# A three-layer block on eight cores: the causal mask taken from TensorE products to a GpSimd select, and GpSimd's bias additions placed between attention pairs

### What does this kernel compute?

```python
x = x + holo_attention(layernorm(x), Wk, Wv, Wo, gate, freqs)   # cumulative sums, no softmax
x = x + layernorm(x) @ sign(weight).T
x = x + attn_b(layernorm(x), ...)
x = x + layernorm(x) @ sign(weight).T

def attn_b(x, Wq, bq, Wk, bk, Wv, bv, Wo, bo):     # 16 heads of 64
    Q, K, V = heads(x @ Wq.T + bq), heads(x @ Wk.T + bk), heads(x @ Wv.T + bv)
    wei = einsum('bhqd,bhkd->bhqk', Q, K) / sqrt(64)
    wei = where(tril(ones((t, t))), wei, -inf)
    out = einsum('bhqk,bhkd->bhqd', softmax(wei), V)
    return merge(out) @ Wo.T + bo
```

### Which lines change?

The two mask products of a diagonal unit go. In their place GpSimd clears, in the first 128 columns of both heads' exponentials, the elements above the diagonal (`affine_select`, in place), and `av` of a diagonal unit waits for that select and no longer for the exponential alone. GpSimd's other work in the second phase (the bias additions `bo_add` to the stream and the square roots of the layer norm) stood in one run of its own; now it is put into the same walk over the units: an addition after each pair of chunk 0, further ones in the first two pairs of chunks 2 and 3, and the roots in the units whose pieces call for them.

```diff
+            def mask(n):
+
+                pb = PB[:, (n % 4) * 1024:(n % 4) * 1024 + 1024].rearrange(
+                    "p (h q) -> p h q", h=2)[:, :, 0:128]
+                g.wait_ge(a_exp, n + 1)
+                g.affine_select(pb, pb, [[0, 2], [1, 128]], ALU.is_ge, 0.0, base=0,
+                                channel_multiplier=-1).then_inc(p_sel, 1)
+
+            def root(c, t):
+                g.wait_ge(v_mv, c * 4 + t + 1)
+                chained(g.tensor_scalar(RS4[:, t:t + 1], MV4[:, 2 * t + 1:2 * t + 2], 1e-5,
+                                        None, ALU.add))
+                g.tensor_tensor(RS4[:, t:t + 1], RS4[:, t:t + 1], NHALF[:, 0:1], ALU.pow
+                                ).then_inc(p_r4, 1)
+
-            for c in range(2):
-                for t in range(4):
-                    bo_add(c, t)
-            for c in range(NCH):
-                for t in range(4):
...
-                if c < 2:
-                    for t in range(4):
-                        bo_add(c + 2, t)
+            for n in range(NU):
+                c, p, kt = unit(n)
+                if kt >= 4 * c:
+                    mask(n)
+                for m in e_at(n):
+                    if m % 20 < 8 and m % 2 == 1:
+                        root(m // 20, (m % 20) // 2)
+                if c == 0 and kt == 3:
+                    bo_add(p // 4, p % 4)
+                if c >= 2 and p in (0, 1) and kt in (0, 2):
+                    bo_add(c, 2 * p + kt // 2)
+            for t in range(4):
+                root(3, t)
...
-                                    start=True, stop=not diag, tile_position=(r0, 0))
-                if diag:
-                    for h in range(2):
-                        ins = t_.matmul(ps[:, h * 512:h * 512 + 128], IDENTB[:], MASKB[:],
-                                        start=False, stop=True)
+                                    start=True, stop=True, tile_position=(r0, 0))
...
             def av(n):
                 c, p, kt = unit(n)
-                t_.wait_ge(a_exp, n + 1)
+                if kt >= 4 * c:
+                    t_.wait_ge(p_sel, 4 * (c * 8 + p) + kt - 4 * c + 1)
+                else:
+                    t_.wait_ge(a_exp, n + 1)
```

More of the change, by code:

```diff
@@ L225, in build_program @@
         t_s, t_av, t_e = sem("t_s"), sem("t_av"), sem("t_e")
+        p_sel = sem("p_sel")
         p_ln = (sem("p_ln1"), sem("p_ln2"), sem("p_ln3"))
```

### Where does the old version spend its time?

One profiled execution on the slowest core, in us unless ns is written; L12 is line 12 of the kernel. 1 busy time (PEld: TensorE's weight loads), 2 busy tenths in 40 slices (PEclk: granted clock), 3 DMA queues, 4 the chain that ended last, 5 costly groups with the idle time before them and its releaser, 6 DMA issues.

```text
span 1151.3 us, 14959 instructions; the slowest of 8 cores (1143.6 to 1151.3 us)
## 1 busy us (share of the span) xinstructions
PE 865.3 (75%) x4271; PEld 358.9 (31%) x4352; DVE 585.5 (51%) x958; ACT 633.1 (55%) x901; POOL 147.3 (13%) x226
## 2 busy tenths in 40 slices
PE   0545378789778897799846656788798889988886
PEld 0212133334333443344412222333232323323233
DVE  5477677875877677786410043453343233322244
ACT  7746533375344734444401356567777787787720
POOL 2201121121130221200100230002100110000000
PEclk9866789999898898899977856999999999999989
DMA  9999996545244341435397730002100120000001
GB/s 244 197 132 111 223 235 125 181 138 183 110 145 166 118 148 65 138 129 192 146 298 263 238 138 15 10 30 105 46 5 29 65 83 2 1 19 20 19 19 73
DMA packets 42686, 132.39 MB, mean 115 GB/s; under 512 B 3952, under 2 KB 18288, under 8 KB 39152
## 3 DMA queue, kind: packets, MB, share of 16 engines
q1 hardware_dynamic: 34288, 116.76, 30.7%
q0 software_dynamic: 8320, 14.68, 10.5%
HBM read 112.55 MB, written 44.04 MB: 136 GB/s over the span
## 4 chain that ended last, share of the span: by engine, by line
PE 50%; issue 13%; ACT 13%; DVE 12%; DMA 5%; SPq 3%; POOL 2%; ACTq 1%; DVEq 0%; POOLq 0%
PE PJB L644 10%; PE PTR L491 8%; PE PJA L491 6%; PE PKV L484 5%; PE PJB L491 5%; PE PJA L484 4%; PE PKV L622 3%; PE PJA L622 3%; PE PJB L484 3%; DMA RING<-woa_s 2%; ACT R L1126 2%; DVE R L737 2%; DVE RING L869 2%; SPq L315 2%; DVE RING L870 2%
## 5 line engine op out<-in xcount | busy, mean ns | idle before, releaser
L644 PE MATMUL PJB<-R 128*128 128x512 bf16 (+3 forms) x612 | 178.4, 372 | 44.3 <-DVE RING L870 41.7
L484 PE MATMUL PKV<-R 128*128 128x512 bf16 x506 | 131.3, 417 | 37.3 <-DVE R L715 31.9
L1126 ACT ACTIVATE R<-PKV 128x1024 bf16<-128x1024 f32 x128 | 130.7, 1021 | 19.9 <-PE PKV L622 15.5
L1126 ACT ACTIVATE R<-PJA 128x1024 bf16<-128x1024 f32 x96 | 98.4, 1025 | 56.3 <-PE PJA L622 56.3
L491 PE MATMUL PJA<-RING,XN 128*128 128x512 bf16 x242 | 72.9, 464 | 51.2 <-ACT XN L979 48.7
L622 PE MATMUL PKV<-R 64*128 64x512 bf16 (+1 forms) x320 | 62.7, 384 | 37.4 <-ACT R L1126 34.1
L499 PE MATMUL PTR<-IDENTB,LNB 128*128 128x128 bf16 x512 | 42.4, 242 | 62.1 <-DVE LNB L785 58.1
L1012 ACT ACTIVATE R<-PKV,CNT 128x512 f32<-128x512 f32 x32 | 21.8, 682 | 121.2 <-PE PKV L484 121.2
L484 PEld LDWEIGHTS PKV<-R 128*128 128x128 bf16 x512 | 53.5, 106 | 110.6 <-issue 62.0
L484 PE MATMUL PJA<-XN,RING 128*128 128x512 bf16 x247 | 61.4, 400 | 27.6 <-DVE R L816 26.7
L644 PEld LDWEIGHTS PJB<-R 128*128 128x128 bf16 x640 | 44.2, 102 | 88.3 <-issue 88.2
(11 more groups left out here) (116 smaller groups left out, 1398.6 us busy)
## 6 DMA issues: line engine op xcount, KB each, us to landing
RING<-wsg_s SPq DMA_DIRECT2D x5, 2048.0 KB, 10.2
X<-x SPq DMA_DIRECT2D x16, 512.0 KB, 10.8
RING<-woa_s SPq DMA_DIRECT2D x4, 2048.0 KB, 10.4
RING<-wvb_s SPq DMA_DIRECT2D x4, 2048.0 KB, 10.4
RING<-wq_s SPq DMA_DIRECT2D x4, 2048.0 KB, 9.3
x_s<-X SPq DMA_DIRECT2D x16, 512.0 KB, 3.3
RING<-wkb_s SPq DMA_DIRECT2D x4, 2048.0 KB, 11.3
X<-x_s SPq DMA_DIRECT2D x16, 512.0 KB, 5.3
```

The source lines that it names most:

```text
L484: ins = t_.matmul(out, w[:, i * 1024 + c0:i * 1024 + c0 + 128], src[:, i * 512:i * 512 + 512], start=(i == 0), stop=(i == 7))
L644: ins = t_.matmul(PO2[h][:, q0:512], VS[:, va + h * 64:va + h * 64 + 128], pb[:, h * 512:h * 512 + nq], start=(kt == 0), stop=(kt == 4 * c ...
L1126: s_.activation(pb, ps[:], AF.Exp, scale=0.125).then_inc(a_exp, 1)
```

### How fast was the old version?

| | before |
|---|---|
| time, median of 3 runs | 1156.57 us (1152.69 to 1183.51) |
| profiled execution, its time | 1152.9 us |
| its span, slowest core | 1151.3 us |
| PE busy in the span | 865.3 us (75%) |
| PEld (weight loads) busy | 358.9 us (31%) |
| DVE busy | 585.5 us (51%) |
| ACT busy | 633.1 us (55%) |
| POOL busy | 147.3 us (13%) |
| PE busy from 850 to 950 us of the span | 86.84 us of 100 |
| ACT busy there | 79.11 us |
| POOL busy there | 11.43 us |

### Did it help?

The kernel now needs 1.1% more time.

The changed kernel takes 1167.06 us (median of 4 runs, 1165.0 to 1168.89) beside 1154.92 us for the kernel before in the same set of runs: a ratio of 1.0111, 95% interval 1.008 to 1.0142. It is slower by about 1.1%, or 12 us by the medians; the forecast was 1146 us with a range up to 1166. The ratio leaves out one slow run of the kernel before, at 1183.51 us. The span of the profiled execution grew from 1151.3 to 1165.4 us.

What follows compares the result with a forecast made beforehand. The prediction took TensorE to set the pace, with ScalarE close behind. It summed 16 us gained less 6 us given back, some 10 us, to 1146 us, with a range of 1130 to 1166 us.

Steps and rivals of the forecast that it cites:

- Gain from the removed products: Second phase, diagonal units: removing 256 mask products that delay exponentials gains 0.4 to 0.6 us a pair, 13 to 19 us.
- Length of a select: GpSimd, diagonal units: one select over a quarter of an addition's elements, one operand, takes 0.4 to 0.7 us.
- What the selects give back: Between exponential and av: the select about uses up 0.5 us of slack; perhaps 0.1 to 0.3 us a pair, 3 to 10 us.
- In chunk 0 little is lost: Chunk 0: a pair of about 7 us has room for four selects and an addition of 2.4 us.
- The strongest way to the other side: Diagonal: selects over 1 us make GpSimd the limit, TensorE waits; 25 to 30 us lost, about 1182 us; over 2% slower 0.08.

### Why was the prediction wrong?

**The main cause of the measured 12 us: the selects, for which TensorE waits in its fixed order, cost 23 us, more than twice what the mask products had cost.** Without products and selects (diagonal blocks unmasked) the kernel takes 1146.18 us, 0.9912 of before; with the selects 1.0111. Products kept beside the selects give 1.0135, and products kept without selects, so that only the order of GpSimd's instructions is new, give 1.0001: neither the products' absence nor that order by itself makes the kernel slower.

The prediction added up a gain and a loss, and mis-sized both, the loss by far. Nor do the two simply add: with the products kept the selects cost 15.5 us and not 23, and beside the selects taking the products out brought only some 3 us, inside the noise. The traces show where the overlap lies: TensorE's waits for selects are 15.0 us without the products and 7.3 us with them.

- *Gain from the removed products, forecast 13 to 19 us: too large.* Measured without selects it is 10.2 us (8 to 12 by the interval). In single pairs with the same granted clock before and after it is, for example, 0.32 us (7.22 to 6.90 in chunk 0), 0.43 us (11.61 to 11.18, chunk 1), 0.4 us (15.55 to 15.15, chunk 2) and 0.32 us (19.1 to 18.78, chunk 3), where 0.4 to 0.6 us was forecast. The idea was right: only the part that delayed an exponential counts, not the 36 us that 234 of them were busy.

- *Length of a select, forecast 0.4 to 0.7 us: right,* 452 ns.

- *What the selects give back, forecast 3 to 10 us: the step that failed, 23 us measured.* The forecast counted one loss, a steady 0.1 to 0.3 us a pair, and put two others at nothing.

  The steady loss was sized about right. A select that finds GpSimd free comes between exponential and `av` in 0.69 us instead of the 0.48 us that lay there before. TensorE waits 0.2 to 0.6 us at it, and as it works in fixed order the scores behind that `av` wait too, and with them the next exponential. In pairs at the full granted clock with and without selects that is 0.62 us (11.18 to 11.80) in chunk 1, 0.02 to 0.30 us (mean 0.17) in chunk 2 and 0.03 to 0.30 us (mean 0.23) in chunk 3. Over eight pairs of each of these chunks this makes some 8 us, an estimate from these pairs, inside the 3 to 10.

  Of the two losses that it left out, one is shown outright: the roots of the layer norm. The prediction checked GpSimd's queue for the bias additions, and not for the roots, which now stand in the same queue as the selects. A root waits for VectorE's variance; three of the sixteen fall among diagonal units (one each in chunks 1, 2 and 3), and the select behind one of them is late by that wait and the root's own length. TensorE stood 2.0, 2.3 and 1.7 us at these three selects. With the three roots issued behind the pair's selects the kernel took 1.0029 of before, 9.5 us less; the three pairs themselves came back by 7.0 us, and the rest is not shown to be the roots'.

- *The clock, which the prediction left out too.* From the third pair of chunk 0 to the first of chunk 1 TensorE waits a good deal (in a pair of chunk 0 of the changed kernel 2.3 of 7.5 us for VectorE's copy alone), and its granted clock is 0.50 to 0.79 by pair, a mix of its levels 1.2 and 2.4 GHz (0.5 and 1.0). With the mask products in (three kernels: before, the order alone, products beside selects) the first pair of chunk 1 takes the same time on all eight cores to 0.02 us: 12.93 to 12.95 us without selects, 13.45 to 13.47 us with them. Without the products (three kernels) it differs by core: 13.34 to 16.27 us with selects, 13.34 to 16.18 us with the three roots moved, 12.71 to 14.34 us without selects; and the time is that of the slowest core. On the slowest core of the changed kernel eight products of a piece took 3.62 us in that pair, before 1.89 us. Between the best and the worst core this is 4.8 us in the first four pairs of chunk 1. So the spread is tied to the products' absence; why the clock comes back earlier on one core than on another no run shows.

- *"In chunk 0 little is lost": right, 52.2 to 52.8 us, but not for the reason given.* Most pairs there went from 7.22 to 7.51 us although the products' 0.32 us were saved, because an addition of GpSimd now overlaps VectorE's two multiplications in nearly every pair: they take 2.0 us instead of 1.40, which is the 0.6 us between 7.51 and the 6.90 us without selects. In exchange the stretch from the first pair's copy to the second's, beside which the eight additions had run in one go, fell from 9.85 to 7.51 us.

- *The strongest way to the other side* was put as a select of over 1 us. The mechanism, TensorE held in fixed order, was the right one; the cause, a slow select, was not: it was what stood before the select in the queue, and the time from exponential to `av`.

Open is what makes up the rest of the 23 us: about 7 are shown to be the three roots', some 8 are estimated for the steady waits, and the remaining 8 or so are not assigned. Much of that stands where the granted clock differs (the first two pairs of chunk 1, on the slowest core of each profile, took 28.9 us without selects and 33.4 with them), but no run removed the clock's part without the waits.

### What carries over to other kernels?

An operation moved off a busy engine onto an idle one costs what its result's consumer waits, not its length: look at the time between producer and consumer before the change, and at everything in the new engine's queue that waits for a third engine. Here 128 selects of 0.45 us on an engine that was 13% busy cost 23 us, and 9.5 us came back when three small operations that wait for VectorE were moved out of their way. Nor are the terms of such a change independent: what is taken away may have filled the very wait that is put in. Put work that waits on others where no consumer stands behind it.

### What did the runs show of the hardware?

GpSimd's additions and VectorE's multiplications of two SBUF tiles hold each other up. In the kernel before, timeline of the start of chunk 0 and of a later pair (the addition line covers eight in a row, the multiplication lines two each):

```profile
653.93 19.36 POOL L462 TENSOR_TENSOR X<-X,BVO 128x1024 f32<-128x1024 f32 x8 [75.95 <-DMA X<-x_s]
...
664.12 4.67 DVE L879 TENSOR_TENSOR AT<-RING 64x512 bf16<-64x512 f32 x2 [3.79 <-ACT RING L1142]
...
674.61 1.40 DVE L879 TENSOR_TENSOR AT<-RING 64x512 bf16<-64x512 f32 x2 [4.43 <-ACT RING L1142]
```

And in a pair of chunk 0 of the changed kernel, where one addition ends at 679.16:

```profile
676.82 2.34 POOL L463 TENSOR_TENSOR X<-X,BVO 128x1024 f32<-128x1024 f32 x1
...
678.50 2.01 DVE L894 TENSOR_TENSOR AT<-RING 64x512 bf16<-64x512 f32 x2 [4.10 <-ACT RING L1157]
```

Two multiplications take 1.40 us by themselves, 4.67 us beside a run of additions and 2.01 us beside the end of one. The Trainium skill, SBUF — State Buffer, section "SBUF: two separate sides", says that VectorE and GpSimd share a pair of ports as an exclusive lock, and that an operation of VectorE with two SBUF inputs blocks when a GpSimd operation that reads SBUF has it. The trace agrees. One by one, the two multiplications beside the run took 1.92 and 2.72 us instead of 0.68, and each ended 0.54 us after an addition had ended (666.04 after 665.50, 668.79 after 668.25), as did the one beside a single addition (679.70 after 679.16). The two additions that followed, at 665.46 and 668.21, took 2.79 us each instead of 2.34.
